# Signals, sum operations and epilogue pieces of the mixed attention blocks rearranged in a transformer block kernel

## What was changed

The first grid pass of ScalarE goes to a buffer of its own (the tanh buffer, in 16 bits), and the low part is worked out from that copy, in one operation of three operands. Two of the four sums become one operation over twice the elements, with another sharing of the buffers. The products that need no sum wait for a signal of the low part alone and are issued ahead of the others for both row pairs, except in the first and last step of a block. The grid passes are copies with a constant added, in place of an identity with a bias column. The epilogue of blocks 1 to 5 is cut into smaller pieces over more steps (blocks 0 and 6 keep theirs); its adding-up has five operations in place of seven. The two buffers of row sums move, and the sign of two mixed value tiles turns round with the sums.

```diff
+        gbias = [zbuf[:, u, 0:IB].bitcast(F16) for u in range(2)]
+        hsum, htot = (lw[:, LWA - (2 - n) * D:LWA - (1 - n) * D] for n in range(2))
...
-        smix = [spare.bitcast(F16).rearrange("p (a c) -> p a c", a=2),
-                lw16[:, S1AT:S1AT + 6 * HB].rearrange("p (a c) -> p a c", a=2)]
+        smix = [buf.rearrange("p (a c) -> p a c", a=2) for buf in (spare[:, 0:2 * HB].bitcast(F16), lw16[:, S1AT:S1AT + 4 * HB])]
...
-        SPARSE = (4, 7, 9, 12, 13, 15)
-        H_AT = [DENSE if b in (0, NB - 2) else SPARSE for b in range(NB - 1)]
+        GROUPED = (0, NB - 2)
...
             def pv_mixed(b, h, u, start=False, stop=False):
-                pe.wait_ge(p_ok, b * NP + 2 * h + u + 1)
+                step = b * NP + 2 * h + u + 1
+                pe.wait_ge(shi_ok, step - MB * NP)
+                pe.wait_ge(raw_ok, step - MB * NP)
                 if start:
                     pe.wait_ge(t_ok, 3)
                 else:
                     pe.wait_ge(t_ok, h + 1)
                 j0, j1 = 2 * (2 * h + u), 2 * (2 * h + u) + 1
                 raw, mix = phl[:, u], smix[u]
-                for p in range(HP):
+                def product(p, a, at, v_hi, v_lo, dst, low_dst, fresh=False):
+                    a_hi, a_lo = (a[:, part, at * HB + p * P:at * HB + (p + 1) * P] for part in range(2))
+                    pe.matmul(dst, a_hi, v_hi, start=fresh, stop=False, skip_group_check=True)
+                    pe.matmul(low_dst, a_hi, v_lo, start=False, stop=False, skip_group_check=True)
+                    return pe.matmul(dst, a_lo, v_hi, start=False, stop=stop, skip_group_check=True)
+                def direct(p):
                     if start:
                         pe.wait_ge(acc_out, TB * (b - 1) + 2 * p + 2)
                     side, main = acc[:, 2 * p, :], acc[:, 2 * p + 1, :]
-                    def product(a, at, v_hi, v_lo, dst, low_dst, fresh=False):
-                        a_hi, a_lo = (a[:, part, at * HB + p * P:at * HB + (p + 1) * P] for part in range(2))
-                        pe.matmul(dst, a_hi, v_hi, start=fresh, stop=False, skip_group_check=True)
-                        pe.matmul(low_dst, a_hi, v_lo, start=False, stop=False, skip_group_check=True)
-                        return pe.matmul(dst, a_lo, v_hi, start=False, stop=stop, skip_group_check=True)
-                    product(raw, 0, vtile(j0, -1, P + 1), vtile(j0, VLO, P), side[:, 0:P + 1], side[:, 1:P + 1], fresh=start)
-                    product(raw, 2, vtile(j1, -1, P + 1), vtile(j1, VLO, P), side[:, P + 1:2 * P + 2], side[:, P + 2:2 * P + 2])
-                    product(raw, 3, vmix(h, u, 3, 0), vmix(h, u, 3, 1), main[:, 2 * P:3 * P], main[:, 2 * P:3 * P], fresh=start)
-                    product(mix, 0, vmix(h, u, 2, 0), vmix(h, u, 2, 1), main[:, 3 * P:4 * P], main[:, 3 * P:4 * P])
-                    product(raw, 1, vmix(h, u, 0, 0), vmix(h, u, 0, 1), main[:, 0:P], main[:, 0:P])
-                    product(mix, 1, vmix(h, u, 1, 0), vmix(h, u, 1, 1), main[:, P:2 * P], main[:, P:2 * P])
-                    mm = product(mix, 2, vtile(j1, P, P + 1), vtile(j1, VLO + P, P), side[:, 2 * P + 2:CW], side[:, 2 * P + 2:CW - 1])
-                    if stop and p == 0:
-                        mm.then_inc(m_half, 1)
+                    product(p, raw, 0, vtile(j0, -1, P + 1), vtile(j0, VLO, P), side[:, 0:P + 1], side[:, 1:P + 1], fresh=start)
+                    product(p, raw, 2, vtile(j1, -1, P + 1), vtile(j1, VLO, P), side[:, P + 1:2 * P + 2], side[:, P + 2:2 * P + 2])
+                    product(p, raw, 3, vmix(h, u, 3, 0), vmix(h, u, 3, 1), main[:, 2 * P:3 * P], main[:, 2 * P:3 * P], fresh=start)
+                def summed(p):
+                    if p == 0:
+                        pe.wait_ge(p_ok, step)
+                    side, main = acc[:, 2 * p, :], acc[:, 2 * p + 1, :]
+                    product(p, raw, 4, vmix(h, u, 0, 0), vmix(h, u, 0, 1), main[:, 3 * P:4 * P], main[:, 3 * P:4 * P])
+                    product(p, mix, 0, vmix(h, u, 2, 0), vmix(h, u, 2, 1), main[:, 0:P], main[:, 0:P])
+                    product(p, mix, 1, vmix(h, u, 1, 0), vmix(h, u, 1, 1), main[:, P:2 * P], main[:, P:2 * P])
+                    return product(p, raw, 1, vtile(j1, P, P + 1), vtile(j1, VLO + P, P), side[:, 2 * P + 2:CW], side[:, 2 * P + 2:CW - 1])
+                if start or stop:
+                    for p in range(HP):
+                        direct(p)
+                        mm = summed(p)
+                        if stop and p == 0:
+                            mm.then_inc(m_half, 1)
+                else:
+                    for p in range(HP):
+                        direct(p)
+                    for p in range(HP):
+                        mm = summed(p)
                 mm.then_inc(pv_ok, 1)
...
             def grid_high(n, u):
                 act.wait_ge(exp_ok, n + 1)
+                act.activation(gbias[u], ebuf[:, u], ACT.Copy, bias=GRID).then_inc(grid_ok, 1)
+                act.wait_ge(grid_ok, n - MB * NP + 1)
                 act.wait_ge(pv_ok, n - 1)
-                act.activation(ph[:, u], ebuf[:, u], ACT.Identity, bias=five[:, 0:1]).then_inc(grid_ok, 1)
-                act.wait_ge(grid_ok, n - MB * NP + 1)
-                act.activation(ph[:, u], ph[:, u], ACT.Identity, bias=five[:, 1:2]).then_inc(shi_ok, 1)
-            def h_rows(b):
+                act.activation(ph[:, u], gbias[u], ACT.Copy, bias=-GRID).then_inc(shi_ok, 1)
+            def h_rows(b, ts):
                 act.wait_ge(hbias_ok, b + 1)
-                for t in range(TB):
-                    ins = act.activation(rows(b)[:, t], xs[:, t], ACT.Identity, bias=hbias[:, t:t + 1], scale=rstd[:, 1, t:t + 1])
-                ins.then_inc(h_ok, 1)
+                for t in ts:
+                    act.activation(rows(b)[:, t], xs[:, t], ACT.Identity, bias=hbias[:, t:t + 1], scale=rstd[:, 1, t:t + 1]).then_inc(h_ok, 1)
...
+                if b - 1 in GROUPED and jp == DENSE[3]:
+                    h_rows(b - 1, range(TB))
                     h_row_high(b - 1)
+                elif b >= 2 and b - 1 not in GROUPED:
+                    if jp in (13, 14):
+                        h_rows(b - 1, range(HP * (jp - 13), HP * (jp - 12)))
+                    if jp == 15:
+                        h_row_high(b - 1)
...
             def split_mixed(n, u, own=None):
-                slot = [phl[:, u, :, i * HB:(i + 1) * HB] for i in range(4)]
-                out = [smix[u][:, :, i * HB:(i + 1) * HB] for i in range(3)]
-                ve.wait_ge(shi_ok, n - MB * NP + 1)
+                slot = [phl[:, u, :, i * HB:(i + 1) * HB] for i in range(5)]
+                def slots(first, stride):
+                    return bass.AP(phl, u * 10 * HB + first * HB, [[20 * HB, P], [stride * HB, 2], [5 * HB, 2], [1, HB]])
+                seen = n - MB * NP + 1
+                ve.wait_ge(grid_ok, seen)
                 ve.wait_ge(pv_ok, n - 1)
-                low = mixing(ve.tensor_tensor(pl[:, u], ebuf[:, u], ph[:, u], ALU.subtract))
-                ve.wait_ge(mixed, low)
-                if own is not None:
-                    ve.wait_ge(mixed, mixing(drop_own(u, own)))
-                ve.wait_ge(mixed, mixing(ve.tensor_tensor(out[0], slot[0], slot[1], ALU.subtract)))
-                s1 = mixing(ve.tensor_tensor(slot[1], slot[1], slot[3], ALU.add))
-                ve.wait_ge(mixed, s1)
-                s2 = mixing(ve.tensor_tensor(out[1], slot[1], slot[0], ALU.subtract))
-                ve.wait_ge(mixed, s2)
-                ve.tensor_tensor(out[2], slot[2], out[1], ALU.subtract).then_inc(p_ok, 1)
+                low = ve.scalar_tensor_tensor(out=pl[:, u], in0=ebuf[:, u], scalar=GRID, in1=gbias[u],
+                                              op0=ALU.add, op1=ALU.subtract)
+                if own is None:
+                    low.then_inc(raw_ok, 1)
+                else:
+                    low.then_inc(own_low, 1)
+                    owns[0] += 1
+                    ve.wait_ge(own_low, owns[0])
+                    ve.wait_ge(shi_ok, seen)
+                    drop_own(u, own).then_inc(raw_ok, 1)
+                ve.wait_ge(raw_ok, seen)
+                ve.wait_ge(shi_ok, seen)
+                ve.wait_ge(mixed, mixing(ve.tensor_tensor(slot[4], slot[1], slot[3], ALU.add)))
+                ve.wait_ge(mixed, mixing(ve.tensor_tensor(smix[u].rearrange("p a (i c) -> p i a c", i=2), slots(1, 3), slots(0, 0),
+                                                          ALU.subtract)))
+                ve.tensor_tensor(slot[1], slot[2], smix[u][:, :, HB:2 * HB], ALU.subtract).then_inc(p_ok, 1)
...
-            def add_up(b, first):
-                if first:
+            def mpair(first, stride):
+                return bass.AP(accx, first * P, [[AXT, P], [4 * P, HP], [stride * P, 2], [1, P]])
+            def add_up(b, part):
+                if part == 0:
                     ve.wait_ge(acc_out, TB * (b + 1))
```

(171 more changed lines are left out.)

## What the kernel has to compute

```python
def attn(x, W, b):                       # x: 4096 x 256, normalised rows
    x_tran = x @ W + b
    weights = einsum('bsd,btd->bst', x_tran, x)
    weights = exp(tanh(weights * lw))    # lw[i,j] = 1/(|i-j| + 1e-7), 0 at i == j
    weights = weights * (1 - eye)
    weights = weights / (weights.sum(-1) + 1e-7)
    return weights @ x
x = x + layernorm(attn(layernorm(x), W, b))
x = x + layernorm(moe(layernorm(x)))     # top 2 of 8 experts, routed by the mean row
```

## Baseline

| | |
|---|---|
| time, median of 3 | 1077.33 us (1076.81 to 1077.41) |
| profiled execution | 1078.25 us, span 1076.4 us |
| TensorE busy (PE) | 1043.1 us, 97% |
| VectorE busy (DVE) | 937.4 us, 87% |
| ScalarE busy (ACT) | 734.9 us, 68% |
| GpSimd busy (POOL) | 105.0 us, 10% |
| granted TensorE clock | 0.997 |

### Profiler output for the unedited kernel

One profiled execution on the slowest core, in us unless ns is written; L12 is line 12 of the kernel. 1 busy time (PEld: TensorE's weight loads), 2 busy tenths in 40 slices (PEclk: granted clock), 3 DMA queues, 4 the chain that ended last, 5 costly groups with the idle time before them and its releaser, 6 DMA issues.

```text
span 1076.4 us, 25511 instructions
## 1 busy us (share of the span) xinstructions
PE 1043.1 (97%) x9569; PEld 714.4 (66%) x9569; DVE 937.4 (87%) x1612; ACT 734.9 (68%) x844; POOL 105.0 (10%) x112
## 2 busy tenths in 40 slices
PE   8999999999999999999999999999999999999998
PEld 5666666666666666665666666667666777777675
DVE  8998899988988888889998888887998988898876
ACT  5555545688878887887888886443566677677642
POOL 2222000000000000000000010002810000000001
PEclk9999999999999999999999999998999999999999
DMA  9000001000100100020010014116600000000001
GB/s 323 20 0 0 1 1 52 7 1 0 46 13 0 39 20 0 0 59 0 0 44 15 0 39 118 40 21 201 152 1 21 0 19 19 0 19 19 0 20 40
DMA packets 44714, 36.96 MB, mean 34 GB/s; under 512 B 20544, under 2 KB 42880, under 8 KB 44288
## 3 DMA queue, kind: packets, MB, share of 16 engines
q1 hardware_dynamic: 43776, 36.16, 11.1%
q10 hardware_dynamic: 896, 0.30, 0.1%
HBM read 24.88 MB, written 7.37 MB: 30 GB/s over the span
## 4 chain that ended last, share of the span: by engine, by line
PE 70%; DVE 21%; issue 4%; ACT 3%; DMA 1%; POOL 0%; SPq 0%; ACTq 0%; DVEq 0%
PE sc L658 19%; PE sc L903 15%; DVE phl L1393 4%; PE acc L778 3%; PE acc L976 3%; PE acc L974 3%; PE acc L975 3%; PE acc L777 3%; PE acc L670 3%; PE acc L672 3%; PE acc L674 3%; PE acc L779 3%; DVE zbuf L1342 2%; PE sc L647 2%; DVE phl L1398 2%
## 5 line engine op out<-in xcount | busy, mean ns | idle before, releaser
L1033 ACT ACTIVATE zbuf<-zbuf 128x1024 f32<-128x1024 f32 x128 | 134.9, 1054 | 139.0 <-DVE zbuf L1342 138.4
L1342 DVE TENSOR_TENSOR zbuf<-sc,lw 128x1024 f32<-128x1024 f32 x128 | 156.4, 1222 | 52.3 <-PE sc L658 49.9
L658 PE MATMUL sc<-xtTh,xnTh 128*128 (+1 forms) x508 | 151.1, 379 | 1.1 <-ACT xnTh L1072 1.1
L658 PE MATMUL sc<-xtTl,xnTh 128*128 (+1 forms) x508 | 151.1, 379 | 0.0
L658 PE MATMUL sc<-xtTh,xnTl 128*128 (+1 forms) x508 | 151.1, 379 | 0.0
L903 PE MATMUL sc<-xtTh,vmat 128*128 (+1 forms) x512 | 141.5, 379 | 0.0
L1038 ACT ACTIVATE ebuf<-zbuf 128x1024 f32<-128x1024 f32 x128 | 135.3, 1057 | 4.7
L534 POOL TENSOR_TENSOR rstd<-vtmp,half 128x4 f32<-128x4 f32 x28 | 36.2, 1294 | 766.8 <-DVE vtmp L1305 444.0
L1393 DVE TENSOR_TENSOR phl<-ebuf,phl 128x1024 f16<-128x1024 f32 x80 | 97.5, 1218 | 12.0 <-ACT phl L1102 11.4
L1183 ACT ACTIVATE ebuf<-sc,b1sel 128x512 f32<-128x512 f32 x128 | 80.1, 677 | 21.5 <-PE sc L903 21.5
L1100 ACT ACTIVATE phl<-ebuf,five 128x1024 f16<-128x1024 f32 x80 | 92.0, 1150 | 2.7
(11 more groups left out here) (318 smaller groups left out, 2936.0 us busy)
## 6 DMA issues: line engine op xcount, KB each, us to landing
xres<-in_L_attn_x_dram SPq DMA_DIRECT2D x8, 512.0 KB, 6.7
xn_f<-in_L_attn_x_dram SPq DMA_DIRECT2D x14, 256.0 KB, 2.9
lw<-in_L_ffn_w_dram SPq DMA_DIRECT2D x14, 256.0 KB, 5.8
out_dram<-xres SPq DMA_DIRECT2D x7, 512.0 KB, 2.9
x1keep<-xn_f SPq DMA_DIRECT2D x6, 512.0 KB, 2.6
xres<-x1keep SPq DMA_DIRECT2D x12, 256.0 KB, 5.2
xnTh<-in_L_ffn_w_dram SPq DMA_DIRECT2D x8, 256.0 KB, 4.2
xnTl<-in_L_ffn_w_dram SPq DMA_DIRECT2D x8, 256.0 KB, 6.4
```

The lines of the kernel that those rows point to most:

```text
L658: mm = pe.matmul(sc[:, u, s, :], tr(jm, h, k, (2 * u + s) * P, P), tr(im, b, k, 0, IB), start=(i == 0 and k == 0), stop=(i == 2 and k == K ...
L1033: act.activation(zbuf[:, u], zbuf[:, u], ACT.Tanh).then_inc(tanh_ok, 1)
L1342: ve.tensor_tensor(zbuf[:, u].rearrange("p (s c) -> p s c", s=2), sc[:, u], lwpair(b, jp), ALU.mult).then_inc(z_ok, 1)
```

## Measured

The edit saved 3.5% of the run time.

| | before | after |
|---|---|---|
| median, us | 1077.37 (1076.81 to 1077.76) | 1039.26 (1038.90 to 1039.52) |
| span of the profiled execution, us | 1076.4 | 1037.5 |
| VectorE busy, us | 937.4 | 919.9 |
| ScalarE busy, us | 734.9 | 720.8 |
| five mixed blocks, us | 447.1 | 409.5 |

The ratio is 0.9646 (0.963 to 0.9663): 38 us faster. The mixed blocks run from the first `weigh` of block 2 to the first of block 7, read off the start times of that operation in the traces; nearly all of the gain, 37.6 of 38.9 us of the spans, lies there.

The account below looks back on a forecast made before the run. No engine alone limits the mixed blocks; VectorE and TensorE wait on each other. Overlapping savings weren't added: floor 396 us, 48 below now, VectorE's limit near 400, half counted, about 25 us: 1052 us, 1036 to 1069, 0.88 faster.

Parts of the forecast that it names:

- The floor: Five mixed row blocks: TensorE's 4.95 us a step, 396 us for 80 steps, 48 us below the stage's about 444.
- most of TensorE's 25 us of waiting: Mixed blocks: six of fourteen products start about 1.8 us before the last sum, covering most of 25.0 us in 38 waits.
- evens what is left: Mixed blocks: spreading the epilogue over steps evens what waiting remains after the other changes; no size of its own given.
- The low part from the first pass: VectorE in the mixed blocks: low part waits for the first grid pass, not the second; 11.4 us of waiting goes.
- The joined sum: VectorE's sums: one operation fewer saves some 0.2 us a step, 16 us over the stage, if the 425 ns rate holds.
- the slow four-dimensional pattern: Joined sum at the full-precision rate, 1.22 us, costs 0.35 us a step: 1082 us; chance of slower 0.07.
- ScalarE's two grid passes stay: ScalarE in the mixed blocks: its two grid passes remain; no saving was priced for them.
- half of the 48 us: Mixed blocks: of the 48 us above TensorE's floor, half was counted on as gain, about 25 us.

## Afterwards

### Why the time fell by half as much again as forecast

The forecast was 1052 us, 25 us faster, and the kernel took 1039.26 us, 38 us faster (ratio 0.9646, 0.963 to 0.9663). The measured time lies near the low end of the stated 1036 to 1069 us. That it lies inside owes something to the width of the range, as the terms below show.

**The main cause.** In five row blocks TensorE, VectorE and ScalarE hold one another in a chain: TensorE's products need VectorE's sums, its scores follow the products, and VectorE and then ScalarE need the scores. Of the gain, about 16 us come from loosening that chain and 22 us from shorter operations and waits in it. With the early start of the sum-free products and the spread epilogue both undone the kernel took 1055.5 us (ratio 0.9792): the two together bring 16 us, in this order of undoing. The other 22 us come from the shorter chain. Of these, 6.4 us are the low part of the weights made from the first grid pass of ScalarE (1063.8 against 1057.4 us in the old schedule, that is with both undone), about 2 us the joined sum in place of two sums that don't wait for each other (1057.4 against 1055.5 us, barely clear), and 14 us (1063.8 us, ratio 0.9869, against before) what is left: the copies of ScalarE, the adding-up in five operations, one dependent wait less among the sums, and TensorE's order of products (those without a sum first, for both row pairs), which no run undid. Those 14 us weren't taken apart by a run. The trace of one block, 2.85 us shorter than before with these parts alone, gives an estimate: about 1.2 us for the missing wait (two sums start 0.34 us apart in place of 0.45, and it counts in some ten of sixteen steps), 0.7 to 1.0 us for the products (behind a wait 2.61 us in place of 3.01 from the first product to the next scores), 0.4 us for the adding-up (three operations of 0.42 and two of 0.69 us in place of seven of 0.42) and 0.3 us for ScalarE's shorter passes. The split depends on the order of undoing: going back to the second grid pass and to two sums costs 5 us with the chain loosened (1044.6 us) and 8 us without (1063.8 against 1055.5 us).

**The floor was right.** The forecast said that TensorE can't go under 4.95 us a step, 396 us for the 80 steps against some 444. Quiet steps still last 4.95 us, and the five blocks now take 409.5 us in place of 447.1. The traces agree with a floor there, since VectorE waits for the scores in such steps, 0.95 us, and TensorE is busy throughout.

**Which wait would go was right, and what it is worth was not.** The forecast gave most of TensorE's 25 us of waiting to the early start. The waits on the last sum did go, from 33 steps to 5. But with the early start alone undone they stand in only 11 steps, and the kernel took 1042.9 us, 3.6 us more; with the spread epilogue alone undone it took 1040.8 us, 1.5 us more; with both undone 16 us more. Either makes a heavy step harmless: the spread leaves few steps with more work than TensorE's 4.95 us, and the early start lets TensorE do 1.0 us of products before a late sum. Neither is the cause by itself, and the forecast's "evens what is left" for the spread put them in an order that the runs don't bear out.

**The low part from the first pass was right and counted too high.** VectorE's waiting for the grid fell from 11.4 to 3.9 us. It was worth 6.4 us in the old schedule, as part of the wait falls in steps where VectorE has slack. In the changed schedule, having back this wait and two sums costs 5 us together (1044.6 us), most of it in one step of a block, 7.26 us in place of 6.16.

**The joined sum** ran at the rate that was hoped for: 0.69 us for 1024 columns against 0.43 for 512, so the slow four-dimensional pattern that would have made it 1082 us did not come about (0.35 us more in each of 80 steps is 28 us, which on top of the 1052 us would be 1080). The sums of a step went from 1.81 to 1.62 us, the 0.2 us of the forecast. Not all of it is from joining: two sums that don't wait for each other took 1.68 us.

**The steps that missed.** "ScalarE's two grid passes stay": their instances went from 1150 and 1148 to 1058 and 1057 ns, 14.6 us of ScalarE in 80 steps, and the diff showed it, a constant in place of a bias column. The Trainium skill, "ScalarE: Activation LUTs", section "What ACT_TABLE_LOAD costs", states that each pointer operand of this kind adds about 93 ns; the trace agrees with 92 and 91 ns. In the old schedule the shorter passes took little off VectorE's wait for the grid: with the second-pass low part and two sums it was 9.6 us in place of 11.4. In the changed kernel, where ScalarE is busy 71.8 of the 81.8 us of a block, no run put the longer passes back. The adding-up in five operations, the missing wait and the order of TensorE's products were given no price either, and by the estimate these are most of the 14 us above. And the last step, "half of the 48 us", was a guess for how much the engines would still hold each other up: the five blocks lost 37.6 us.

**What still holds it up.** A block is 81.8 us for a floor of 79.2. The longest step, 7.9 us, has the sum of rows (1.95 us) and one operation that took 2.00 us where its like take 0.42.

### What to carry to other kernels

Where three engines hand a tile round in a ring, look at the sum over heavy and quiet steps, not at one wait: here smoothing the load and giving the consumer something to do ahead of the last producer each won most of what both together did (12.6 and 14.7 us of 16.2, all else of the change being there), so the second of the two was worth little. Price every changed operation and every changed order on each engine of the ring, then ask who waits there: 0.11 us between two VectorE operations was paid in most steps, while 92 ns in each of two ScalarE passes took, in the old schedule, only 1.8 us off VectorE's waiting. Undoing one part alone tells little where parts replace each other; undo them together as well, and list what no run undoes.

### What the runs showed of the hardware

Behind a wait TensorE's product matmuls started further apart than in a quiet step: many lay 0.12 to 0.13 us apart in place of 0.06, through seven products in the kernel before and through three in a run with the new order of products. Register instructions of TensorE's queue stand between the matmuls there (420 on the first line of the products, 46 ns the median); that they are the cause is not shown.

One sum of 512 columns in each block took 2.00 us (2.16 in the last block after) in place of 0.42, before and after. Its place in the timeline of VectorE after:

```profile
527.10 2.00 DVE L1430 TENSOR_TENSOR phl<-phl 128x512 f16<-128x512 f16 x1
```

and GpSimd's at that time:

```profile
526.72 2.10 POOL L557 TENSOR_TENSOR xn_f<-xn_f,mk 128x1024 f32<-128x1024 f32 x1 [15.05 <-ACT accx L1122]
```

GpSimd's operation over two tensors runs from 526.72 to 528.82, and VectorE's sum ends at 529.10, just behind it. The Trainium skill, "SBUF — State Buffer", section "Who interferes with whom", states that a VectorE instruction with two SBUF inputs contends with a GpSimd one that reads SBUF, the later one waiting for the earlier to end. The trace agrees, 1.58 us lost; that moving GpSimd's work would give them back was not tried. In the busy columns such a wait counts as work: about five times 1.58 us of VectorE's 376.9 us.
